# A new order of the slots and of the opening, and the first products of the last stage among the last operations of the attention

### What is the reference?

```python
x = x + L0_xattn(layernorm(x), ctx, ctx)     # biases on q, k, v and o; softmax over the keys
x = x + L0_ffn(layernorm(x))                 # 8 experts, top 1, silu, 128 -> 512 -> 128
x = x + L1_xattn(layernorm(x), ctx, ctx)     # position bias per head; e / (1 + sum(e)); mask
x = x + L1_ffn(layernorm(x))
# L1_ffn:
h = square(relu(einsum('bsd,fd->bsf', x, W_fc)))          # 128 -> 512
y = einsum('bsf,df->bsd', h, W_proj)                      # 512 -> 128
for _ in range(5):                                        # mem starts at 0
    mem = 0.9 * mem + y - (mem - 1 > 0)
    spikes += (mem - 1 > 0)
return spikes / 5
```

### What was edited?

In every slot of both layers, TensorE now turns the maxima after the last value product, turns the outputs before the normalized x, and turns the normalized outputs before the key product; ScalarE copies in the matching order. The last batch of each layer gathers its values in the other PSUM bank. GpSimd's mix comes near the head of its slot. In the opening, the first half of the first x comes first, with a semaphore of its own; its statistics run before the wait for the other loads, the first two normalizations and the first low half of q run on VectorE, and clearing the value tiles moves to GpSimd, clearing the position tile to a later slot. At the end of the second layer, the last stage's first products of batch 0 stand before the last value product, its second products of batch 0 and first products of batch 1 stand before the output projection, and membrane 0 stands before the statistics of batch 3. Left out below are the counts of the waits.

```diff
+        def o_bank(b):
+
+            return M[0] if b == B - 1 else M[1]
+
...
-                def maxima_turn():
-                    if cur:
-                        pe.wait_ge(ly["mT_copied"], 2 * b + 1)
-                        m_turn(b, par, 1)
-
-                def outputs_turn():
-                    if old:
-                        pe.wait_ge(ly["o_copied"], b)
-                        for n in range(QT * NPK):
-                            q, tile = n // NPK, n % NPK
-                            mm = pe.transpose(M[1][:, n * P:(n + 1) * P], Osb[par1][:, tile, q * P:(q + 1) * P], eye[:, :])
-                        mm.then_inc(ly["ot_done"], 1)
-
                 pair(0)
-                if ly["bias"]:
-                    maxima_turn()
+                if ffn and s == B:
+                    pe.wait_ge(ly["exp_done"], 8 * B - 1)
+                    ffn_start(ffn, -2)
                 if old:
                     pv(b - 1, par1, 3)
+                if cur:
+                    pe.wait_ge(ly["v_copied"], b + 1)
+                    m_turn(b, par, 1)
+                pair(1)
+                if old:
+                    pe.wait_ge(ly["o_copied"], b)
+                    if s == B:
+                        pe.wait_ge(ly["x_added"], B - 1)
+                    for n in range(QT * NPK):
+                        q, tile = n // NPK, n % NPK
+                        mm = pe.transpose(M[1][:, n * P:(n + 1) * P], Osb[par1][:, tile, q * P:(q + 1) * P], eye[:, :])
+                    mm.then_inc(ly["ot_done"], 1)
                 if ffn and s == B:
-                    ffn_start(ffn, -2)
-                if ly["position"]:
-                    maxima_turn()
-                pair(1)
-                if ly["position"]:
-                    outputs_turn()
+                    ffn_start(ffn, -1, "second")
                 if new:
                     pe.wait_ge(ly["xn_ready"], b + 3)
                     if cur:
...
                     mm.then_inc(ly["xnT_done"], 1)
-                if ly["bias"]:
-                    outputs_turn()
...
                 pair(3)
+                if old:
+                    pe.wait_ge(ly["ot_norm"], b)
+                    for q in range(QT):
+                        mm = pe.transpose(M[1][:, q * P:(q + 1) * P], attn[:, q, :], eye[:, :])
+                    mm.then_inc(ly["aT_done"], 1)
+                if ffn and s == B:
+                    ffn_start(ffn, -1, "first")
                 if new and not keys_ahead(ly, s):
                     pe.wait_ge(ly["q_copied"], b + 3)
                     pe.wait_ge(ly["ctx_loaded"], 16 * b + 48)
                     pe.matmul(M[0][:, 0:S], W["k", ly["index"]][:, :], ctxT[par][:, :], start=True,
                               stop=True).then_inc(ly["k_done"], 1)
-                if old:
-                    pe.wait_ge(ly["ot_norm"], b)
-                    for q in range(QT):
-                        mm = pe.transpose(M[1][:, q * P:(q + 1) * P], attn[:, q, :], eye[:, :])
-                    mm.then_inc(ly["aT_done"], 1)
...
-                    if old:
+                    if s == B - 1:
+                        pe.wait_ge(ly["mT_copied"], 2 * B)
+                    elif old:
                         pe.wait_ge(ly["x_added"], b)
...
-                act.activation(Osb[par][:, :, :].rearrange("p t n -> p (t n)"), M[1][:, :], ACT.Identity,
+                act.activation(Osb[par][:, :, :].rearrange("p t n -> p (t n)"), o_bank(b)[:, :], ACT.Identity,
...
                 exp(0)
-                if cur and ly["bias"]:
-                    m_copy(b, 1)
+                if ffn and s == B:
+                    act.wait_ge(ly["pv_done"], NG * B - 2)
+                    ffn_start(ffn, -2)
                 if old:
                     o_copy(b - 1, 1 - par)
                 if ffn and s == B:
-                    ffn_start(ffn, -2)
-                if cur and ly["position"]:
+                    act.activation(table_warm[:, :], spike_bias[:, :], ACT.Sigmoid).then_inc(warmed, 1)
+                    ffn_start(ffn, -1, "second")
+                if cur:
                     m_copy(b, 1)
...
-                if new and not keys_ahead(ly, s):
-                    keys_on_scalar(act, ly, b, nxt)
...
+                if new and not keys_ahead(ly, s):
+                    keys_on_scalar(act, ly, b, nxt)
...
-                    if b == -1:
-                        act.wait_ge(inited, N_INIT)
+                    if b <= 0 and ly["bias"]:
+                        act.wait_ge(cleared, 2 * (b + 2))
...
+            v.wait_ge(loaded, 16 * N_LOADS)
+            v.tensor_scalar(qkbs[:, 0:1], qkb[:, 0:1], QK / float(np.sqrt(DH)), None, ALU.mult).then_inc(inited, 1)
+            v.tensor_scalar(qkbs[:, 1:2], qkb[:, 1:2], QK, None, ALU.mult).then_inc(inited, 1)
             v.tensor_scalar(Kt[0][:, :, :], Kt[0][:, :, :], rows[:, 0:1], None, ALU.add).then_inc(inited, 1)
+            v.tensor_scalar(vb[:, :], ones32[:, :], qkb[:, 2:3], None, ALU.mult).then_inc(inited, 1)
             v.tensor_scalar(q_const[:, :, :], q_const[:, :, :], rows[0:KB, 1:2], None, ALU.add).then_inc(inited, 1)
...
-                if ly["position"] and s < 0:
-                    if s == -1:
+                if s < 0:
+                    if s == -1 and ly["position"]:
                         add_experts(v, 2)
                     if s != -2:
                         norm_sums(v, b + 3, ly["norm_own"])
                     norm_moments(v, b + 3, ly["norm_own"], ly["xvar"], applied(b + 3))
-                    if s == -3:
+                    if s == -3 and ly["position"]:
                         add_experts(v, 1)
                         norm_sums(v, 1, ly["norm_own"])
+                    if s == -3 and ly["bias"]:
+                        first_tiles_on_vector(v)
                     if s < -1:
                         norm_apply(v, b + 3, xn[1 - par], ly["xrstd"], ly["xn_ready"])
+                    if s == -3 and ly["bias"]:
+                        v.wait_ge(loaded_x1, 16)
+                        norm_sums(v, 1, ly["norm_own"])
                     if s == -2:
                         v.wait_ge(ly["q_hi"], 1)
                         v.tensor_tensor(q_lo[par][:, :], qf[:, :], q_hi[par][:, :], ALU.subtract).then_inc(ly["q_lo"], 1)
...
-                elif ahead:
-                    norm_stats(v, b + 3, ly["norm_own"], ly["xvar"], applied(b + 3))
-                if s == -3 and ly["bias"]:
-                    first_tiles_on_vector(v)
...
+                if ffn and s == B:
+                    ffn_start(ffn, -1)
...
+        def clear_values(pool, i):
+            pool.memset(Vt[i][:, :, :, :], 0.0).then_inc(cleared, 1)
+            pool.wait_ge(cleared, 2 * i + 1)
+            pool.memset(Vheads[i][:, :, :, DH], 1.0).then_inc(cleared, 1)
+
+        def clear_positions(pool):
+            pool.memset(pos_parts[:, :, :], 0.0).then_inc(zeroed, 1)
+            pool.wait_ge(zeroed, 1)
+            pool.memset(pos_parts[:, 0:PARTS, :], MROW).then_inc(zeroed, 1)
+
         def key_rests_on_gpsimd(pool, ly, b, nxt):
             if nxt:
...
                 if cur and ly["position"]:
                     parts(b, par, 1)
+                    if s < B - MIX:
+                        mix_on_gpsimd(pool, b + MIX)
                 if s < 0 and ly["position"]:
...
-                    norm_apply_on_gpsimd(pool, ly, b + 3, nxt, 1 - par)
+                    if s == -2:
+                        clear_values(pool, 1)
+                    if s == -1:
+                        norm_apply_on_gpsimd(pool, ly, b + 3, nxt, 1 - par)
                 if s == -3 and ly["bias"]:
                     key_rests_on_gpsimd(pool, ly, -2, False)
...
-                if ly["position"] and 0 <= s < B - MIX:
-                    mix_on_gpsimd(pool, b + MIX)
...
-        def ffn_start(slot_fn, s):
-            slot_fn(s, s % 2, s)
+        def ffn_start(slot_fn, s, *part):
+            slot_fn(s, s % 2, s, *part)
 
         def ffn_loop(eng, slot_fn):
-            for s in range(-1, 2):
+            for s in range(2):
                 slot_fn(s, s % 2, s)
             with eng.Fori(1, 2) as i:
...
+                if s == 0:
+                    membrane(b, par)
                 if exists(s, 3):
                     norm_stats(v, b + 3, ff["norm_own"], ff["var"], (ly[1]["xn_ready"], B) if s == -3 else (ff["xn"], b + 3))
-                if exists(s, 0):
+                if s != 0 and exists(s, 0):
                     membrane(b, par)
...
-            def slot_fn(b, par, s):
-                if exists(s, 2):
+            def slot_fn(b, par, s, part=None):
+                if part in (None, "first") and exists(s, 2):
                     pe.wait_ge(ff["xTc"], b + 3)
...
-                if exists(s, 3):
+                if part in (None, "turn") and exists(s, 3):
...
-                if exists(s, 1):
+                if part in (None, "second") and exists(s, 1):
                     pe.wait_ge(ff["sq"], b + 2)
```

(46 more changed lines are left out.)

### Where does the old version spend its time?

How to read it: one execution, slowest core, us unless ns; L and a number is a source line. 1 busy time by engine, 2 the same in 40 slices (tenths; PEclk the granted TensorE clock), 3 DMA queues, 4 the chain that set the end, 5 groups by cost and what they waited for, 6 DMA issues and landing times.

```text
span 434.8 us, 9212 instructions
## 1 busy us (share of the span) xinstructions
PE 338.6 (78%) x3164; PEld 195.4 (45%) x3164; DVE 297.0 (68%) x762; ACT 253.3 (58%) x436; POOL 152.4 (35%) x255
## 2 busy tenths in 40 slices
PE   1499998879988934999941759889789888968882
PEld 0133344434443522998940213434434443457771
DVE  5677888888774666466614766878787873238885
ACT  2128878877668310665521137768777867457772
POOL 3431333245200205654027364445354210444500
PEclk9999999999888765899985555998998978789997
DMA  4214432333111041354212122112111100000001
GB/s 145 60 55 136 139 85 90 98 84 80 59 54 55 11 149 34 112 158 123 45 51 66 51 64 68 29 51 60 49 32 58 56 5 6 2 2 0 24 26 48
DMA packets 36062, 27.37 MB, mean 63 GB/s; under 512 B 6080, under 2 KB 32064, under 8 KB 36016
## 3 DMA queue, kind: packets, MB, share of 16 engines
q1 hardware_dynamic: 33040, 23.55, 18.7%
q0 software_dynamic: 1248, 2.56, 2.8%
q10 hardware_dynamic: 1728, 0.66, 0.6%
HBM read 14.22 MB, written 4.13 MB: 42 GB/s over the span
## 4 chain that ended last, share of the span: by engine, by line
PE 48%; DVE 20%; POOL 10%; issue 10%; ACT 6%; DMA 4%; SPq 1%; POOLq 0%; ACTq 0%; DVEq 0%
PE M L343 11%; DVE nm L651 9%; PE S L292 9%; PE S L1232 5%; PE S L1251 5%; PE M L434 3%; PE M L445 2%; DVE tmp L1364 2%; PE M L415 2%; POOL xn L620 2%; PE M L352 2%; DVE Pt L1367 2%; POOL w_ff L1148 2%; PE M L1420 1%; DMA wq<-in_wq 1%
## 5 line engine op out<-in xcount | busy, mean ns | idle before, releaser
L651 DVE TENSOR_REDUCE nm<-S 128x2 f32<-128x512 f32 x256 | 164.6, 688 | 44.4 <-PE S L292 37.9
L508 ACT ACTIVATE Pt<-S 128x1024 f32<-128x1024 f32 x128 | 130.2, 1019 | 43.0 <-PE S L301 40.5
L292 PE MATMUL S<-Kt,Qt 32*128 32x256 f16 x512 | 84.8, 309 | 17.2 <-DVE nm L651 6.2
L301 PE MATMUL S<-Qt,Kt 32*128 32x256 f16 x512 | 77.5, 299 | 0.7 <-ACT Pt L508 0.7
L343 PE MATMUL M<-Pt,Vt 128*32 128x256 f32 x1024 | 76.4, 421 | 0.1
L292 PEld LDWEIGHTS S<-Kt,Qt 32*128 32x128 f16 x512 | 23.1, 95 | 79.3 <-DVE nm L651 53.9
L627 POOL TENSOR_TENSOR rstd<-ve,mhalf 128x2 f32<-128x2 f32 x24 | 17.5, 728 | 67.9 <-DVE ve L605 67.7
L343 PEld LDWEIGHTS M<-Pt,Vt 128*32 128x32 f32 x1024 | 28.7, 117 | 27.6 <-issue 13.6
L1279 ACT ACTIVATE hf<-S,b1c 128x128 f32<-128x128 f32 x92 | 26.3, 368 | 18.3 <-PE S L1232 17.0
L805 POOL TENSOR_TENSOR q_lo<-qf,q_hi 128x256 f16<-128x256 f32 x15 | 10.2, 678 | 67.5 <-ACT q_hi L543 49.5
L1141 POOL DMA_INDIRECT xt<-normed_x,source x23 | 22.2, 967 | 20.1 <-PE M L1242 13.5
(11 more groups left out here) (174 smaller groups left out, 542.6 us busy)
## 6 DMA issues: line engine op xcount, KB each, us to landing
w_ff<-in_w SPq DMA_DIRECT2D x8, 512.0 KB, 4.0
ctxT<-in_ctxT SPq DMA_DIRECT2D x16, 128.0 KB, 2.6
Pt<-in_mask SPq DMA_DIRECT2D x8, 256.0 KB
Qt<-q_hi SPq DMA_DIRECT2D x28, 64.0 KB, 1.9
Kt<-k_hi SPq DMA_DIRECT2D x28, 64.0 KB, 1.9
sorted_y<-ysb SPq DMA_DIRECT2D x23, 64.0 KB
Kt<-k_lo SPq DMA_DIRECT2D x16, 64.0 KB, 1.9
Qt<-q_const SPq DMA_DIRECT2D x16, 64.0 KB, 3.5
```

The source lines that it names most:

```text
L292: mm = pe.matmul(S1[h % 2][:, q, :], Qt[b % NBUF][rows_of(h), h // HG, q * P:(q + 1) * P], Kt[b % NBUF][rows_of(h), h // HG, :], start=Tru ...
L301: mm = pe.matmul(S2[pair % 2][:, hh, k, :], Kt[b % NBUF][rows_of(h), h // HG, k * P:(k + 1) * P], Qt[b % NBUF][rows_of(h), h // HG, :], st ...
L508: act.activation(Pt[i // 2][:, 2 * j:2 * j + 2, :].rearrange("p a n -> p (a n)"), S2[i % 2][:, :, :, :].rearrange("p a k n -> p (a k n)"), ...
L651: v.tensor_reduce(nm[par][:, h // 8, :, h % HG, h // HG % 2], S1[h % 2][:, :, :], AX.X, ALU.max, negate=True)\
```

### How fast was the old version?

| | us |
|---|---|
| median of 3 runs | 433.56 (433.47 to 438.4) |
| the profiled execution, its own time | 437.06 |
| its span in the trace | 434.8 |
| PE busy | 338.6 (78%) |
| DVE busy | 297.0 (68%) |
| ACT busy | 253.3 (58%) |
| POOL busy | 152.4 (35%) |

### What happened to the run time?

Run time went down by 3.0%.

The changed kernel takes 422.69 us (median of 4 runs, 421.31 to 423.57). The kernel before took 435.7 us beside it (median of 4). The ratio is 0.9696 (95% interval 0.9617 to 0.9775): faster by 3%. The profiled execution after took 421.31 us, with a span of 419.2 us at a mean granted clock of 0.889. The two traces differ by 15.6 us, more than the medians, because the profiled execution of before was one of its longer ones (437.06 us, clock 0.872).

The account below looks back on a forecast made before the run. Three stretches were taken to count: the loads-bound opening, attention slots paced by a TensorE, VectorE and ScalarE ring, and a last stage paced by VectorE's membranes. 433.6 - 3.7 - 3 - 2.5 + 1.5 gave about 425.8 us, range 419.5 to 432.

Parts of the forecast that it names:

- outputs-first term: In some 14 attention slots, copying outputs before keys removes TensorE's 0.72 us wait: ceiling 10 us, 3 taken.
- The slot terms: In the attention slots of both layers: 3 us from outputs before keys and 2.5 us from moving GpSimd's mix.
- The mix term: In four second-layer slots, GpSimd's mix moves from the end to idle time at the head: 2.5 of at most 5.8 us.
- The opening: Before the attention slots, loading half of x first and running its statistics before other loads land gains 3.7 us.
- the faster low half of q: In the opening, q's low half done on VectorE gives some 0.4 us of the gain.
- The last stage: At the end, membrane 0 starts earlier, but batch 3's statistics follow it and membrane 1 slips: about 1.5 us lost.
- The way in which it could have been slower: In most slots ScalarE's late maxima copy delays exponentials 0.4 us, while the last stage loses 4: about 438 us, chance 0.04.

### Why was the prediction right in direction and too small in size?

The prediction was 425.8 us with a range of 419.5 to 432, a gain of 7.8 us, and it held a change within 2% for likelier (0.53) than a gain of over 2% (0.43). The kernel became faster by 3%, 422.69 us against 435.7, by about 13 us. The main cause is the order of the attention slots: the normalized outputs are turned and copied ahead of the keys, and GpSimd's mix, the adding of the experts' outputs, no longer stands ahead of its split of the maxima. These two moves alone brought the kernel before from 436.6 to 424.17 us (ratio 0.9712); the outputs ahead of the keys alone brought it from 434.9 to 427.21.

- The step that failed is the size of the outputs-first term. The trace of before showed TensorE waiting 0.72 us for the copied outputs in a slot. Over 14 slots that is 10 us, and the prediction took 3, because the value product behind it would then wait for the keys. It did not: ScalarE's copy of the keys ended at 78.82, and the value product started at 79.07 directly behind the projection. With this move alone the slots became shorter by 0.70 us in the first layer (13.98 to 13.28) and 0.74 in the second (14.90 to 14.16), at full granted clock in all four, and the time fell by 7.7 us. The slot terms together were put at 5.5 us; the two moves brought 12.4.
- The mix term had about the right size and the wrong reason, so its size was luck. The mix was said to be able to hold up the next slot's statistics. In the trace of before it held up the split of the maxima, which GpSimd did behind it; TensorE then waited 1.35 us to turn them and VectorE 1.27 us for TensorE. Put back at the end of its slots in the changed kernel, the mix cost 1.74 us over four slots at full clock; 2.5 was predicted. The whole time rose by 4.5 us there, to 427.19, in part because stretches outside these slots had a lower clock. The two moves overlap in the second layer: with the mix at the head, the keys-first order no longer cost anything in its first four slots (13.69 to 13.70 us, 13.64 on the mean with the change).
- The opening gave 2.76 us at the first scores, not 3.7. The loads came 1.44 us earlier and the transposes of the first normalized x 3.54 us earlier, as argued. Then ScalarE, which works in order, spent 1.28 us on issuing two DMAs of the keys before it copied the turned x, which cost 1.0 us; before the change this issuing lay in the wait for the normalization. Of the 0.4 us for the faster low half of q, 0.16 came, because the scores then waited for the high half's DMA (3.24 us idle). The Trainium skill's page "PSUM — Partial Sum Buffer", section "Engine vs sequencer instructions", states that ScalarE's queue is strictly first in, first out; the trace agrees, with the copy at 9.93 behind an issue from 8.60 to 9.88.
- The last stage was read rightly in sign and in its wait; two sizes inside it were off. A loss of 1.5 us was predicted, and from the last residual add but one to the end the change takes 66.14 us instead of 64.95, at a granted clock of 0.89 in both. All traces agree in sign: with the old order of the end this stretch took 63.37 to 64.95 us in three of them, with the new one 65.88 to 68.29 in four. The last residual add was to come 4.3 us later and membrane 0 2.7 us earlier; counted from the add before, they came 2.7 later (15.80 instead of 13.08) and 4.5 earlier (16.14 instead of 20.59). The residual add was late, membrane 0 started right behind it, and the statistics of batch 3 behind membrane 0 left TensorE idle for 3.54 us. With those statistics put back in front, the idle time was 0.41 us and membrane 1 began 7.07 instead of 11.09 us after the residual add; the stretch took 63.81 us. The prediction did not count the clock: behind the long wait the second product of batch 1 ran at 0.65 and took 2.83 us, behind the short one 1.95 at 1.00. That the whole kernel becomes faster by it was not shown.
- The way in which it could have been slower, a maxima copy behind the output copy that delays the exponentials, did not appear: a steady slot of the first layer took 13.27 us with the new order and 13.27 to 13.31 with the old one put back. In one slot the new order even gained 0.79 us (14.06 to 13.27), because VectorE's shift of the maxima, 0.17 us in the other steady slots, took 1.03 us beside a GpSimd memset and TensorE no longer waited for it. The Trainium skill's page "SBUF — State Buffer", section "SBUF: two separate sides", states that certain VectorE instructions and a GpSimd one cannot hold a shared pair of ports together: whichever starts first has it for its whole instruction, and the other is blocked. The end of the shift at 85.86, 0.04 us behind the memset's, agrees with such a block; that the memset was first does not show, as the record of the shift begins 0.04 us before the memset's, and in the trace of before 0.40 us (88.38 and 88.78). A GpSimd add was running when the shift began in both; no run separates the two.

What stays open is how much of the 13.2 us by which the slots differ in the two traces is clock. The second layer's first, third and fourth slots had a granted clock of 0.89, 0.96 and 0.93 before and 1.00 after, and no run here held the clock fixed. The slots compared at 1.00 above are free of it.

### What carries over to other kernels?

Where an engine waits in every slot for a copy that stands behind another copy on an in-order engine, and a chain of the slot runs through that wait, count the whole wait as the gain unless a row shows what would wait in its place. Look at what stands behind a long operation on a side engine: here the mix was better placed behind the short split that TensorE waited for. An operation moved ahead of the statistics that feed the next batches can make its own result early and the stage late: follow what is delayed through to the next engine.

### What did the runs show of the hardware?

The granted clock moved a single block's time by more than a move shortened a slot: the 16 matmuls of the second product of batch 0 took 1.95 us in a stretch at 1.00, and 3.50 us in one at 0.62, a mix of the two levels (1.2 and 2.4 GHz). One of the last slots of the first layer took 12.37 us at 0.91 before the change, and 13.57 at 0.75 in the changed kernel with the keys put ahead of the outputs again. So what a move is worth in a slot was read only where both kernels show 1.00.

A wait can cost more than its own length. In all four traces with membrane 0 ahead of the statistics TensorE stood idle for 3.54 us, and the second product of batch 1 right behind took 2.76 to 3.44 us; with the idle time down to 0.41 us it took 1.95. The length of the idle time does not settle it alone: in the three traces with the old order of the end, the second product of batch 0 came behind 2.28 to 2.29 us of it and took 2.80, 2.56 and 1.95 us.

Two DMA issues on ScalarE took 1.28 us of its time in the opening, and the next copy waited 1.0 us for their end although no semaphore asks for it.
